# The second half of a depthwise convolution as folded products on the tensor engine, with idle matmuls in three gaps and new step orders

## Chip, cores and metric

The kernel runs on all eight cores of one Trainium2 chip. Each core works on two of the sixteen sequences of the batch, and nothing passes between the cores. The metric is the device time of the slowest core, in microseconds (us); for the kernel before it is the median of three runs. Engines are called PE (TensorE, matrix products), DVE (VectorE), ACT (ScalarE) and POOL (GpSimd); SP only issues DMA transfers.

## The reference, cut to what matters

```python
x = x + attention(layernorm(x), W_attn, W_proj)     # 16 heads, 64 landmarks, 6 rounds of an iterative inverse
x = x + ffn(layernorm(x), ...)                      # an FFT product, folded into one 128 x 128 matrix
x = x + mamba(layernorm(x), W_in, conv_w, conv_b, W_x, W_dt, b_dt, A_log, D, W_out)
x = x + ffn(layernorm(x), ...)

def mamba(x, ...):
    x_, res = split(x @ W_in)                       # 128 -> 256 and 256 channels
    x_conv = depthwise_conv4(pad(x_, 3)) + conv_b   # each channel by itself, four taps in time
    x_conv = silu(x_conv)
    delta, Bm, Cm = split(x_conv @ W_x)
    delta = softplus(delta @ W_dt + b_dt)
    y = selective_scan(x_conv, delta, -exp(A_log), Bm, Cm, D)
    return (y * silu(res)) @ W_out
```

x is 16 x 256 x 128, all in float32. A core has two sequences of 256 rows, called element 0 and element 1.

## The kernel before

Channels lie on the 128 partitions and time along the free dimension. The 256 inner channels of the Mamba block are two halves (d = 0 and d = 1) of 128.

Every engine has a list of steps written out by hand, `ORDER` (lines 42 to 85). A word such as `drive.4/0` is the step `drive`, its part 4, for element 0. Each engine works through its list strictly in that order; a step waits on semaphores for what it reads. So the order of the lists is the schedule, and a step that waits holds up all that stands behind it on its engine.

The steps that matter here, in the order in which one element passes through them:

- `square`, `cube` (PE, a group of 32 short matmuls each, line 502), `S`, `cube` (DVE) and `G` (POOL, line 1036): six rounds of the inverse. `L`, `LT`, `L_sums`, `L_values`: the last part of the attention.
- `proj` and `f` (PE), `proj`, `ffn1`, `stats`, `norm` (DVE, each pair with a short ACT step for 1/sqrt): projection, first FFN, layer norm. The sum of rows that ends the attention is `yT`, the normalised rows are `m_xn`.
- `norm` (PE transposes into bank 0, ACT copies them to `xpT`), `conv` (PE, line 591).
- `conv` (ACT, `v_exp`, line 893), `cut_v` (DVE), `v_gate` (ACT, Ln and Exp, lines 884 and 885), `u` (DVE, `silu_v`, line 1266): the convolved rows times their sigmoid.
- `delta`, `bc`, `res`, `x2T` (PE, with steps of the same names on ACT and DVE), `soft` (ACT and DVE, gives `delta` and `du`).
- `b` (PE), `drive` (DVE or PE), `decay` (ACT, line 943), `scan` (DVE, line 1328, one instruction of 2.3 us), `scan` (POOL, product with C, line 1051), `sum` (PE, line 691): the selective scan, eight parts for each element.

The convolution is made in two ways. For channels of half 0 PE uses weights `wconv` = `win` x tap, made once on POOL (`mamba_weights`, line 1009): four products, each with the rows shifted by one step in time, add up in bank 2 (line 599). For half 1 PE makes one plain product (line 596, bank 0), and DVE applies the four taps in `convolve` (line 1246): one `tensor_scalar` and three `scalar_tensor_tensor` of 128 x 256, each linked to the one before.

`keep_busy(dst, n)` (line 391) issues n matmuls of 128 x 512 bf16 on zeros whose result nobody reads. `IDLE` (line 34) says how many stand before which step: nine at the start and one more before `xn/0`.

Of the kernel before, what the change touches and what calls it, by code (L numbers as in the profile page):

```python
# [33 lines left out]
IDLE = {"x": (9, 0), "xn": (1, 0), "K": (0, 0), "N": (0, 0), "Y0": (0, 0), "square": (0,) * 2 * NITER,  # L34
        "cube": (0,) * 2 * NITER, "proj": (0, 0), "norm": (0, 0), "conv": (0, 0),
# [13 lines left out]
        xn/0 landmarks/0 xn/1 K/0 v/0 landmarks/1 N.0/0 N.1/0 v/1 K/1 N.0/1 NT.0/0 N.1/1 NT.1/0 sums/0 NT.0/1  # L49
        N_values/0 NT.1/1 sums/1 w/0 N_values/1 turn_weights/0 w/1 Y0/0 L.0/0 fold_back/0 Y0/1 fold_projections/0  # L50
        square.0/0 square.0/1 L.0/1 cube.0/0 cube.0/1 square.1/0 square.1/1 cube.1/0 cube.1/1 LT.0/0 square.2/0
        square.2/1 L.1/0 cube.2/0 cube.2/1 square.3/0 LT.0/1 square.3/1 cube.3/0 cube.3/1 square.4/0 L.1/1 square.4/1
        cube.4/0 LT.1/0 square.5/0 cube.4/1 cube.5/0 L_sums/0 L_values/0 square.5/1 proj/0 LT.1/1 f/0 cube.5/1
# [8 lines left out]
        L_sub.0/0 Yc.1/1 Yc.2/0 L_sub.0/1 LT.0/0 Yc.2/1 L_sub.1/0 Yc.3/0 Yc.3/1 LT.0/1 Yc.4/0 Yc.4/1 Yc.5/0 L_sub.1/1
        LT.1/0 L_sums/0 proj/0 LT.1/1 Yc.5/1 stats/0 L_sums/1 norm/0 fold_late/0 conv/0 v_gate/0 res/0 x2T/0 proj/1
        res_gate/0 delta/0 stats/1 soft/0 bc/0 norm/1 decay.0/0 conv/1 res/1 v_gate/1 duT/0 x2T/1 res_gate/1 decay.1/0
        delta/1 decay.2/0 bc/1 diag.2/0 soft/1 diag.1/1 decay.0/1 decay.3/0 duT/1 decay.1/1 diag.3/1 decay.2/1
        diag.4/0 decay.3/1 decay.4/0 diag.5/1 decay.4/1 decay.5/0 decay.5/1 diag.6/0 decay.6/0 decay.7/0 decay.6/1
# [8 lines left out]
        x/0 xn/0 x/1 pool/0 xn/1 landmarks/0 pool/1 K/0 landmarks/1 K_sum/0 N.0/0 N.1/0 K/1 N.0/1 NT.0/0 N.1/1 NT.1/0
        K_sum/1 NT.0/1 sums/0 NT.1/1 w/0 sums/1 w/1 Y0/0 L.0/0 Y0/1 L_sub.0/0 S.0/0 S.0/1 L.0/1 cube.0/0 cube.0/1
        S.1/0 S.1/1 cube.1/0 L_sub.0/1 cube.1/1 S.2/0 S.2/1 L.1/0 cube.2/0 L_sub.1/0 cube.2/1 S.3/0 S.3/1 cube.3/0
        cube.3/1 S.4/0 L.1/1 S.4/1 cube.4/0 L_sub.1/1 S.5/0 cube.4/1 cube.5/0 L_sums/0 L_values/0 S.5/1 proj/0 ffn1/0
# [1329 lines left out]
```

## Time and profile before

| what | value |
| --- | --- |
| median of 3 runs | 156.12 us (155.84 to 157.53) |
| profiled execution, its own time | 157.8 us |
| span of its slowest core (core 3) | 155.1 us |
| spans of the other cores | 151.6 to 154.9 us |
| PE / DVE / ACT / POOL busy on the page | 140.5 / 126.5 / 83.9 / 61.4 us |
| instructions | 3689 |

The page describes the slowest core. The profiled execution's time is 2.7 us more than the span of its slowest core. Four of the eight cores have a mean granted PE clock of 1.000 or close to it, the other four have less.

### The profile page before, as it was taken

The numbers are of one execution on the slowest core, as the hardware profiler recorded it, in microseconds if no ns is written. First come the engines' busy times: TensorE is split into PE (matmuls) and PEld (weight loads), VectorE is DVE, ScalarE is ACT, GpSimd is POOL, SyncE is SP. The second block draws the span as 40 slices with busy tenths as digits, with TensorE's granted clock in tenths as the row PEclk, the third lists the DMA queues.
The fourth block names the chain that finished last, engine by engine and source line by source line (L and its number), as shares of the span: only waits on it lengthen the run. The fifth ranks groups of instructions, "written<-read, shape, count | busy, mean of one in ns | idle before, by whom it ended". The sixth has DMA issues, their size and how long they took to land.

```text
span 154.9 us, 3689 instructions; the slowest of 8 cores (151.6 to 155.1 us)
## 1 busy us (share of the span) xinstructions
PE 140.5 (91%) x1484; PEld 101.9 (66%) x1484; DVE 126.5 (82%) x219; ACT 83.9 (54%) x203; POOL 61.4 (40%) x57
## 2 busy tenths in 40 slices
PE   6599999999999999999979786866999999999991
PEld 2288767777997988887767574535547546645781
DVE  0848997579777778668878789999999999999983
ACT  3334696313544551526388759999995798030011
POOL 8021309404367156101000000601999599896100
PEclk9959999999999999999999689999999999999999
DMA  5778300000000000000000180028345651000002
GB/s 106 157 186 145 69 2 4 4 2 4 0 4 4 4 0 4 4 4 0 4 0 0 22 225 31 0 61 246 92 82 61 120 129 34 0 0 0 0 0 68
DMA packets 8048, 7.28 MB, mean 47 GB/s; under 512 B 2496, under 2 KB 5728, under 8 KB 8032
## 3 DMA queue, kind: packets, MB, share of 16 engines
q1 hardware_dynamic: 7888, 6.99, 20.2%
q8 instruction: 11, 0.18, 0.5%
q10 hardware_dynamic: 144, 0.07, 0.2%
q14 instruction: 5, 0.04, 0.1%
HBM read 6.76 MB, written 0.29 MB: 46 GB/s over the span
## 4 chain that ended last, share of the span: by engine, by line
PE 70%; ACT 8%; DVE 7%; DMA 6%; issue 4%; POOL 3%; DVEq 0%; POOLq 0%
PE PS L502 18%; PE PS L691 14%; PE PS L657 5%; DMA c_ring<-c_dram 3%; POOL arena L1051 3%; PE PS L599 3%; PE PS L539 3%; PE PS L465 3%; PE PS L545 3%; PE PS L455 3%; PE PS L387 2%; ACT arena L943 2%; DMA xin<-in_L_attn_a_x 2%; PE PS L439 2%; PE PS L484 1%
## 5 line engine op out<-in xcount | busy, mean ns | idle before, releaser
L1051 POOL TENSOR_TENSOR arena<-arena,c_ring 128x1024 f32<-128x1024 f32 x15 | 35.0, 2360 | 36.9 <-DVE arena L1328 36.9
L1328 DVE TENSOR_TENSOR_SCAN arena<-arena,PS 128x1024 f32<-128x1024 f32 x16 | 35.9, 2276 | 0.1
L943 ACT ACTIVATE arena<-delta,negA 128x255 f32<-128x255 f32 x64 | 26.8, 494 | 9.7 <-DVE arena L1328 9.7
L502 PEld LDWEIGHTS PS<-work 64*64 64x64 f32 x832 | 27.3, 133 | 4.1 <-issue 3.4
L502 PE MATMUL PS<-work 64*64 64x72 f32 x832 | 29.3, 225 | 0.0
L691 PE MATMUL PS<-arena,tb 128*128 128x512 f32 x60 | 28.0, 599 | 0.9 <-POOL arena L1051 0.8
L1036 POOL TENSOR_TENSOR work<-work 128x576 f32<-128x576 f32 (+1 forms) x12 | 14.6, 1228 | 21.0 <-DVE work L1161 17.7
L691 PEld LDWEIGHTS PS<-arena,tb 128*128 128x128 f32 x60 | 10.8, 190 | 11.7 <-issue 8.5
L779 ACT ACTIVATE work<-work 128x576 f32<-128x576 f32 (+1 forms) x12 | 7.1, 605 | 11.2 <-DVE work L1169 11.2
L657 PE MATMUL PS<-arena 128*128 128x256 f32 x48 | 11.6, 385 | 1.4 <-DVE arena L1328 1.4
L787 ACT ACTIVATE chains<-mv,eps_c 128x2 f32<-128x2 f32 x8 | 2.4, 297 | 18.9 <-DVE mv L1072 18.9
L1312 DVE TENSOR_TENSOR PS<-PS,du 128x1024 f32<-128x1024 f32 x10 | 12.1, 1224 | 0.5
L657 PEld LDWEIGHTS PS<-arena 128*128 128x128 f32 x48 | 8.7, 190 | 4.7 <-issue 3.8
L1161 DVE SCALAR_TENSOR_TENSOR work<-work,PS 128x576 f32<-128x576 f32 x12 | 9.0, 751 | 2.8 <-PE PS L502 2.7
L1169 DVE SCALAR_TENSOR_TENSOR work<-PS,work 128x576 f32<-128x576 f32 x10 | 7.6, 756 | 2.3 <-POOL work L1036 1.3
L779 ACT ACTIVATE arena<-PS 128x512 f32<-128x512 f32 (+1 forms) x10 | 7.9, 789 | 0.5 <-PE PS L465 0.5
L779 ACT ACTIVATE arena<-tb,bT 128x128 f32<-128x128 f32 x24 | 7.6, 388 | 0.0
L856 ACT ACTIVATE arena<-arena 128x1024 f32<-128x1024 f32 x4 | 4.2, 1054 | 5.1 <-DVE arena L1192 5.1
L836 ACT ACTIVATE arena<-PS,nmaxN 128x256 f32<-128x256 f32 x16 | 6.3, 537 | 0.0
L1185 DVE TENSOR_REDUCE nmaxL<-PS 128x16 f32<-128x1024 f32 x4 | 4.9, 1225 | 1.4 <-PE PS L539 1.4
L1023 POOL TENSOR_TENSOR c_ring<-klu,tb 128x512 f32<-128x512 f32 x2 | 2.1, 1042 | 9.8 <-ACT klu L779 9.8
L672 PE MATMUL PS<-bcs,pick_s 128*128 128x256 bf16 x20 | 3.8, 274 | 1.8 <-DVE PS L1312 1.4
(184 smaller groups left out, 240.3 us busy)
## 6 DMA issues: line engine op xcount, KB each, us to landing
c_ring<-c_dram SPq DMA_DIRECT2D x16, 256.0 KB, 5.9
df<-in_dft SPq DMA_DIRECT2D x1, 320.0 KB, 3.1
xin<-in_L_attn_a_x SPq DMA_DIRECT2D x2, 128.0 KB, 3.2
win<-in_L_attn_b_W_in SPq DMA_DIRECT2D x1, 256.0 KB, 4.3
convw_b<-in_L_attn_b_conv_w SPq DMA_DIRECT2D x1, 256.0 KB, 5.1
xT<-in_xT SPq DMA_DIRECT2D x2, 128.0 KB, 3.6
out_x<-m_xn SPq DMA_DIRECT2D x2, 128.0 KB, 1.8
wqkv<-in_L_attn_a_W_attn SPq DMA_DIRECT2D x1, 192.0 KB, 4.1
```

Of the source, the lines that this page charges most:

```text
L502: mm = pe.matmul(pairs(b)[h, q, c0:ZC], lhs[b][h, q, 0:NL], rhs[b][h, q, c0:ZC], start=True, stop=True)
L657: mm = pe.matmul(banks(b, 2, 2)[:, d, :].rearrange("p (n t) -> p n t", t=T)[:, :, t * P:(t + 1) * P], duT[b][:, t, d * P:(d + 1) * P], dia ...
L691: mm = pe.matmul(bank(b, 0), ident, hc[b][:, k % 2, :, n, :], start=(k == 0 and n == 0), stop=(k == NU - 1 and n == NQ - 1))
L779: return act.activation(dst, src, ACT.Copy, scale=scale)
L836: ins = act.activation(EN[b][:, 4 * s + 2 * j + i, :], bank(b, 2 * j + s)[:, i * T:(i + 1) * T], ACT.Exp, bias=nmaxN[b][:, 4 * j + n:4 * j ...
L943: ins = act.activation(dA[b][:, k % 2, d, n, 1:T], delta[b][:, d, 1:T], ACT.Exp, scale=negA[:, d, NQ * k + n:NQ * k + n + 1])
L1036: pool.tensor_tensor(Gz[b][:, :, c0:ZC], Gz[b][:, :, c0:ZC], Sz[b][:, :, c0:ZC], ALU.subtract).then_inc(E["G_ready"][b], 1)
L1051: pool.tensor_tensor(hc[b][:, k % 2].rearrange("p d n t -> p d (n t)"), hst[b][:, k % 2].rearrange("p d n t -> p d (n t)"), c_ring[b][:, k ...
L1161: dve.scalar_tensor_tensor(out=Sz[b][:, :, :], in0=Yz[b][:, :, :], scalar=Y_IN_S, in1=pairs(b)[:, :, 0:ZC], op0=ALU.mult, op1=ALU.add).the ...
L1169: dve.scalar_tensor_tensor(out=Yz[b][:, :, :], in0=pairs(b)[:, :, 0:ZC], scalar=SS_IN_Y, in1=Gz[b][:, :, :], op0=ALU.mult, op1=ALU.add).th ...
L1312: dve.tensor_tensor(driven(b), bank(b, 1).rearrange("p (n t) -> p n t", t=T).unsqueeze(1) .broadcast_to([P, DT, NQ, T]), du[b][:, :, :].un ...
L1328: dve.tensor_tensor_scan(flat(hst[b][:, k % 2]), flat(dA[b][:, k % 2]), flat(driven(b)), 0.0, ALU.mult, ALU.add).then_inc(E["h_ready"][b], 1)
```

## The change

For half 1 the plain product and DVE's four instructions go. `wconv` becomes twice as wide (one POOL multiplication of 128 x 1024 in place of 128 x 512), the DMA that spreads the taps over the partitions brings 256 channels instead of 128, and the small DMA for `taps` goes. PE makes eight shifted products for each element in place of four and a plain one, all into bank 2. ACT takes both exponentials from bank 2 with the bias folded in, and DVE's `silu_v` reads both halves from bank 2. `delta` on PE loses its wait for `conv1_ready`. `ym` shares the memory of `spe`.

Idle matmuls: `x` ten in place of nine, a new one in front of `landmarks/0`, and three in front of the transposes of `norm/1`.

The lists of PE, ACT, POOL and DVE are new. In the first stretch both elements' `x` and `xn` stand ahead of `pool/0` and `landmarks/0`. POOL's `mamba_weights` moves from ahead of all `G` to between `G.3/1` and `G.4/0`. Towards the end of the inverse the steps of element 0 stand earlier. In the Mamba part `L_values/1`, `proj/1` and `f/1` stand behind `conv/0` on PE and `bc/0` ahead of `delta/0`; on DVE all of element 1's rows up to `norm/1` stand between `u/0` and `delta/0`. From `drive.0/1` on DVE's list is the one of before.

```diff
-IDLE = {"x": (9, 0), "xn": (1, 0), "K": (0, 0), ... "norm": (0, 0), "conv": (0, 0),
+IDLE = {"x": (10, 0), "xn": (1, 0), "pool": (1, 0), "K": (0, 0), ... "norm": (0, 3), "conv": (0, 0),
...
     "PE": """
...
-        square.4/1 cube.4/0 LT.1/0 square.5/0 cube.4/1 cube.5/0 L_sums/0 L_values/0 square.5/1 proj/0 LT.1/1 f/0 cube.5/1
-        L_sums/1 L_values/1 norm/0 fold_late/0 conv/0 proj/1 res/0 x2T/0 f/1 delta/0 bc/0 norm/1 conv/1 res/1 x2T/1
-        b.0/0 duT/0 b.1/0 delta/1 bc/1 b.3/0 sum.0/0 b.0/1 duT/1 drive.2/0 drive.1/1
+        cube.4/0 LT.1/0 square.5/0 square.4/1 cube.5/0 L_sums/0 L_values/0 cube.4/1 proj/0 f/0 LT.1/1 square.5/1
+        L_sums/1 cube.5/1 norm/0 x2T/0 conv/0 fold_late/0 L_values/1 res/0 proj/1 f/1 bc/0 delta/0 norm/1 x2T/1
+        conv/1 res/1 b.0/0 duT/0 b.1/0 delta/1 bc/1 sum.0/0 b.0/1 duT/1 b.3/0 drive.2/0 drive.1/1
...
     "ACT": """
...
-        L_sums/1 norm/0 fold_late/0 conv/0 v_gate/0 res/0 x2T/0 proj/1
-        res_gate/0 delta/0 stats/1 soft/0 bc/0 norm/1 decay.0/0 conv/1 res/1 v_gate/1 duT/0 x2T/1 res_gate/1 decay.1/0
+        norm/0 L_sums/1 x2T/0 conv/0 fold_late/0 v_gate/0 proj/1 bc/0 stats/1
+        res/0 delta/0 norm/1 x2T/1 soft/0 res_gate/0 decay.0/0 conv/1 res/1 v_gate/1 duT/0 res_gate/1 decay.1/0
...
     "POOL": """
-        landmarks/0 landmarks/1 K_sum/0 K_sum/1 pickers/0 mamba_weights/0 G.0/0 ... G.3/1 G.4/0 G.4/1 G.5/0
+        landmarks/0 K_sum/0 pickers/0 landmarks/1 K_sum/1 G.0/0 ... G.3/1 mamba_weights/0 G.4/0 G.5/0 G.4/1
...
     "DVE": """
-        x/0 xn/0 x/1 pool/0 xn/1 landmarks/0 pool/1
+        x/0 x/1 xn/0 xn/1 pool/0 landmarks/0 pool/1
...
-        S.5/1 proj/0 ffn1/0 stats/0 cube.5/1 norm/0 L_sums/1 L_values/1 conv/0 cut_v/0 proj/1 u/0 cut_res/0
-        ffn1/1 stats/1 sres/0 delta/0 norm/1 soft/0 conv/1 bc/0 cut_v/1 cut_res/1 drive.0/0 u/1 scan.0/0
+        cube.4/1 proj/0 ffn1/0 stats/0 S.5/1 norm/0 cube.5/1 L_sums/1 cut_v/0 L_values/1 u/0 proj/1 ffn1/1
+        stats/1 norm/1 delta/0 cut_res/0 soft/0 bc/0 sres/0 cut_v/1 drive.0/0 cut_res/1 u/1 scan.0/0
...
             def conv(b, _):
...
-                pe.matmul(bank(b, 0)[:, 0:KC - 1 + T], win[:, P:DI], xpT[b][:, :], start=True, stop=True
-                          ).then_inc(S["v1_ps"], 1)
-                for k in range(KC):
-                    mm = pe.matmul(bank(b, 2)[:, 0:T], wconv[:, k, :], xpT[b][:, k:k + T],
-                                   start=(k == 0), stop=(k == KC - 1))
+                for d in range(DT):
+                    for k in range(KC):
+                        mm = pe.matmul(bank(b, 2)[:, d * T:(d + 1) * T], wconv[:, k, d * P:(d + 1) * P],
+                                       xpT[b][:, k:k + T], start=(k == 0), stop=(k == KC - 1))
...
             def landmarks_k_q(b, _):
+                if b == 0:
+                    keep_busy(bank(1, 2), IDLE["pool"][b])
...
             def v_exp(b, _):
-                act.activation(vgate[b][:, 0, :], bank(b, 2)[:, 0:T], ACT.Exp, scale=-1.0, bias=nconvb[:, 0:1])
-                act.wait_ge(S["conv1_ready"], b + 1)
-                act.activation(vgate[b][:, 1, :], conv1[b][:, :], ACT.Exp, scale=-1.0).then_inc(S["ve_ready"], 1)
+                for d in range(DT):
+                    ins = act.activation(vgate[b][:, d, :], bank(b, 2)[:, d * T:(d + 1) * T], ACT.Exp, scale=-1.0,
+                                         bias=nconvb[:, d:d + 1])
+                ins.then_inc(S["ve_ready"], 1)
...
-            def convolve(b, _):        # DVE: tensor_scalar, then three scalar_tensor_tensor, all 128 x 256
...
             def silu_v(b, _):
-                dve.tensor_tensor(u[b][:, 1, :], conv1[b][:, :], vgate[b][:, 1, :], ALU.mult).then_inc(S["u_ready"], 1)
+                # both halves: scalar_tensor_tensor from bank 2, (bank + convb) * vgate
```

## Rows read from the trace of the kernel before

**Rows 1.** Page, part 1: busy time of each engine, core 3.

```profile
PE 140.5 (91%) x1484; PEld 101.9 (66%) x1484; DVE 126.5 (82%) x219; ACT 83.9 (54%) x203; POOL 61.4 (40%) x57
```

**Rows 2.** Span and mean granted PE clock of each core.

```profile
core 0: 153.1 us, clock 0.989
core 1: 152.2 us, clock 1.000
...
core 3: 155.1 us, clock 0.977
...
core 6: 151.7 us, clock 1.000
```

**Rows 3.** Stages of core 0: length, busy PE, PEld, DVE, ACT, POOL, clock, DMA.

```profile
82.00:84.00 2.00, 1.21 (x11) 1.09 (x10) 1.61 (x8) 1.87 (x7) 0.00 (x0) 1.00 0.00 0
...
86.00:88.00 2.00, 2.00 (x7) 1.55 (x6) 1.72 (x4) 0.34 (x1) 0.00 (x0) 0.50 0.53 98
```

**Rows 4.** Stages of core 3, same columns.

```profile
5.00:10.00 5.00, 3.33 (x15) 2.51 (x15) 3.42 (x15) 1.60 (x7) 1.04 (x1) 0.79 0.82 170
```

**Rows 5.** Timeline of core 6, PE: start, duration, line and operation.

```profile
1.19 4.45 PE L394 MATMUL PS<-idle 128*128 128x512 bf16 x10 [1.19 <-DVE one_c L1366]
...
35.79 6.57 PE L502 MATMUL PS<-work 64*64 64x72 f32 x192
...
62.97 1.07 PE L552 MATMUL PS<-arena,heads_one 128*32 128x256 f32 x16
...
72.02 0.44 PE L380 MATMUL PS<-tb,m_xn 128*128 128x128 f32 x2
...
72.98 0.68 PE L596 MATMUL PS<-xpT,win 128*128 128x259 f32 x2
73.49 1.89 PE L599 MATMUL PS<-xpT,wconv 128*128 128x256 f32 x8
75.22 0.61 PE L572 MATMUL PS<-tb,xT 128*128 128x128 f32 x4
...
84.68 0.68 PE L596 MATMUL PS<-xpT,win 128*128 128x259 f32 x2 [0.56 <-ACT xpT L779]
...
90.65 0.39 PE L672 MATMUL PS<-bcs,pick_s 128*128 128x256 bf16 x2 [0.98 <-DVE PS L1312]
```

**Rows 6.** Timeline of core 6, DVE.

```profile
73.77 0.55 DVE L1250 TENSOR_SCALAR conv<-PS,taps,convb 128x256 f32<-128x256 f32 x1 [0.43 <-PE PS L596]
74.35 1.52 DVE L1253 SCALAR_TENSOR_TENSOR conv<-PS,taps,conv 128x256 f32<-128x256 f32 x3
...
78.30 0.48 DVE L1268 SCALAR_TENSOR_TENSOR u<-PS,convb,work 128x256 f32<-128x256 f32 x1 [0.53 <-ACT work L885]
78.70 0.41 DVE L1270 TENSOR_TENSOR u<-conv,work 128x256 f32<-128x256 f32 x1
...
83.02 0.60 DVE L1092 TENSOR_SCALAR m_xn<-x,mv,rs 128x128 f32<-128x128 f32 x2
...
88.70 0.74 DVE L1244 TENSOR_SCALAR work<-work 128x512 f32<-128x512 f32 x2
...
90.56 0.48 DVE L1268 SCALAR_TENSOR_TENSOR u<-PS,convb,work 128x256 f32<-128x256 f32 x1
...
91.30 2.28 DVE L1328 TENSOR_TENSOR_SCAN arena<-arena,PS 128x1024 f32<-128x1024 f32 x1
```

**Rows 7.** Timeline of core 6, ACT: exponentials of the convolution, element 0, 1.

```profile
75.42 0.47 ACT L895 ACTIVATE work<-PS,nconvb 128x256 f32<-128x256 f32 x1 [2.09 <-PE PS L599]
...
87.12 0.47 ACT L895 ACTIVATE work<-PS,nconvb 128x256 f32<-128x256 f32 x1 [0.98 <-PE PS L599]
```

**Rows 8.** Timeline of core 6, POOL: the folded weights; a pair of `G`.

```profile
24.37 1.27 POOL L1011 TENSOR_TENSOR wconv<-convw_b,win 128x512 f32<-128x512 f32 x1
...
34.99 2.77 POOL L1036 TENSOR_TENSOR work<-work 128x576 f32<-128x576 f32 x2 [8.15 <-DVE work L1161]
```

**Rows 9.** Timeline of core 3, PE: the products of `conv/1` at a lowered clock.

```profile
87.68 2.97 PE L599 MATMUL PS<-xpT,wconv 128*128 128x256 f32 x8
```

More of the change, by code:

```diff
@@ L32 @@
 SLOTS = 4
-IDLE = {"x": (9, 0), "xn": (1, 0), "K": (0, 0), "N": (0, 0), "Y0": (0, 0), "square": (0,) * 2 * NITER,
-        "cube": (0,) * 2 * NITER, "proj": (0, 0), "norm": (0, 0), "conv": (0, 0),
+IDLE = {"x": (10, 0), "xn": (1, 0), "pool": (1, 0), "K": (0, 0), "N": (0, 0), "Y0": (0, 0), "square": (0,) * 2 * NITER,
+        "cube": (0,) * 2 * NITER, "proj": (0, 0), "norm": (0, 3), "conv": (0, 0),
         "delta": (0, 0), "b": (0, 0)}
@@ L48 @@
     "PE": """
[L49 to L53, printed above, removed]
@@ new lines @@
+        N_values/0 NT.1/1 w/0 sums/1 N_values/1 turn_weights/0 w/1 Y0/0 L.0/0 Y0/1 square.0/0 square.0/1 fold_back/0
+        cube.0/0 cube.0/1 square.1/0 square.1/1 fold_projections/0 cube.1/0 cube.1/1 L.0/1 square.2/0 square.2/1
+        cube.2/0 cube.2/1 LT.0/0 square.3/0 square.3/1 cube.3/0 L.1/0 LT.0/1 square.4/0 cube.3/1 L.1/1 cube.4/0 LT.1/0
+        square.5/0 square.4/1 cube.5/0 L_sums/0 L_values/0 cube.4/1 proj/0 f/0 LT.1/1 square.5/1 L_sums/1 cube.5/1
+        norm/0 x2T/0 conv/0 fold_late/0 L_values/1 res/0 proj/1 f/1 bc/0 delta/0 norm/1 x2T/1 conv/1 res/1 b.0/0 duT/0
@@ L62 @@
[L62 to L66 removed]
+        rstd0/0 rstd0/1 xn/0 xn/1 landmarks/0 q/0 v/0 K_exp/0 q/1 landmarks/1 v/1 N.0/0 N.1/0 NT.0/0 K_exp/1 N.0/1
@@ new lines @@
+        NT.1/0 N.1/1 NT.0/1 w/0 NT.1/1 w/1 turn_weights/0 Yc.0/0 Yc.0/1 Yc.1/0 Yc.1/1 fold_back/0 fold_projections/0
+        Yc.2/0 L_sub.0/0 Yc.2/1 Yc.3/0 L_sub.0/1 Yc.3/1 LT.0/0 LT.0/1 Yc.4/0 L_sub.1/0 LT.1/0 Yc.5/0 Yc.4/1 L_sums/0
+        L_sub.1/1 Yc.5/1 proj/0 LT.1/1 stats/0 norm/0 L_sums/1 x2T/0 conv/0 fold_late/0 v_gate/0 proj/1 bc/0 stats/1
+        res/0 delta/0 norm/1 x2T/1 soft/0 res_gate/0 decay.0/0 conv/1 res/1 v_gate/1 duT/0 res_gate/1 decay.1/0
+        delta/1 decay.2/0 bc/1 diag.2/0 soft/1 diag.1/1 decay.0/1 decay.1/1 duT/1 decay.3/0 decay.4/0 decay.2/1
@@ L73 @@
+        scan.2/1 scan.3/1 scan.4/0 scan.5/0 scan.4/1 scan.6/0 scan.7/0 scan.5/1 scan.6/1
     """,
     "DVE": """
[L75 to L78, printed above, removed]
@@ L79 @@
-        stats/0 cube.5/1 norm/0 L_sums/1 L_values/1 conv/0 cut_v/0 proj/1 u/0 cut_res/0 ffn1/1 stats/1 sres/0 delta/0
-        norm/1 soft/0 conv/1 bc/0 cut_v/1 cut_res/1 drive.0/0 u/1 scan.0/0 drive.1/0 sres/1 scan.1/0 delta/1 bc/1
-        soft/1 drive.0/1 scan.0/1 scan.2/0 scan.1/1 drive.3/0 drive.2/1 scan.3/0 scan.2/1 scan.4/0 scan.3/1 drive.5/0
+        x/0 x/1 xn/0 xn/1 pool/0 landmarks/0 pool/1 K/0 landmarks/1 K_sum/0 N.0/0 N.1/0 K/1 N.0/1 N.1/1 NT.0/0 NT.1/0
+        K_sum/1 NT.0/1 NT.1/1 sums/0 w/0 sums/1 w/1 Y0/0 L.0/0 Y0/1 S.0/0 S.0/1 cube.0/0 cube.0/1 S.1/0 S.1/1
@@ new lines @@
+        L_sub.0/0 cube.1/0 cube.1/1 L.0/1 S.2/0 S.2/1 L_sub.0/1 cube.2/0 cube.2/1 S.3/0 S.3/1 cube.3/0 L.1/0 L_sub.1/0
+        S.4/0 cube.3/1 cube.4/0 L.1/1 S.5/0 S.4/1 cube.5/0 L_sub.1/1 L_sums/0 L_values/0 cube.4/1 proj/0 ffn1/0
+        stats/0 S.5/1 norm/0 cube.5/1 L_sums/1 cut_v/0 L_values/1 u/0 proj/1 ffn1/1 stats/1 norm/1 delta/0 cut_res/0
+        soft/0 bc/0 sres/0 cut_v/1 drive.0/0 cut_res/1 u/1 scan.0/0 drive.1/0 sres/1 scan.1/0 delta/1 bc/1 soft/1
+        drive.0/1 scan.0/1 scan.2/0 scan.1/1 drive.3/0 drive.2/1 scan.3/0 scan.2/1 scan.4/0 scan.3/1 drive.5/0
```

54 lines of the change are left out of this document (20 added, 34 removed).

## Prediction

> **What bounds the kernel now.** I read the spans of the cores first [rows 2]. The time is that of the slowest core, and the cores run the same program on the same schedule, so their spread is not work: core 6 needs 151.7 us, core 1 152.2, core 0 153.1 and core 3 155.1, and the longer ones are those with less granted clock. The stages show where. On core 0 PE is busy for only 1.21 of 2 us from 82 to 84, and from 86 to 88 its clock is at the lower level, 1.2 GHz [rows 3]. Core 3 has the same and a second one near 5 to 10 us, after a stage in which PE was busy for two thirds of the time [rows 4]. So one lowered stretch costs 153.1 − 151.7 = 1.4 us, and both cost 3.4. The profiled execution took 157.8 us with a span of 155.1, so 2.7 us lie around the span; the median 156.12 then stands for a slowest core of about 153.4 us, one with a single lowered stretch. A core with neither ends at 151.7 to 152.2.
>
> I then read one undisturbed core, core 6, engine by engine. Up to 75 us its PE never stops: six groups of `square` and `cube` take 6.57 us, 1.09 each [rows 5], and the next instruction stands right behind. From `scan.0/0` at 91.3 us [rows 6] DVE never stops until the last scans. Between the two neither is full: a chain passes through PE, ACT and DVE in turn. The convolution lies in that stretch. What the change is worth is decided by when `scan.0/0` can start, as DVE's list behind it is almost unchanged.
>
> **What goes.** DVE loses 0.55 + 1.52 = 2.07 us for each element, 4.1 us together [rows 6]; `u` gains 0.07 each, as its second half becomes the 0.48 us form in place of 0.41 [rows 6], so 4.0 us net. If DVE were the bound between 66 and 91 us that would be the gain. It is not: the first of the four instructions stood behind 0.43 us of waiting for PE, and the exponentials waited not for DVE but for PE's last shifted product [rows 6, 7].
>
> **What comes on PE.** The plain product began at 72.98, the four shifted ones at 73.49, and what follows them at 75.22 [rows 5]: 0.51 for the one, 1.73 for the four. Eight take 3.46, so PE does 3.46 − 2.24 = 1.22 us more for each element, and both halves of the exponential wait for the end of them. The two exponentials cost what they did. Below I follow the chain on core 6.
>
> 1. Inverse, first part. PE is full, and a new order of the same work does not shorten it. Both `x` and `xn` ahead of `pool/0` and one idle matmul hold `landmarks/0` back by some 0.8 us, but `xn/1` (0.6 us) is then already done; I take +0.1. Bounds, from what DVE and PE wait in that part: −0.6 to +0.6.
> 2. POOL's `mamba_weights` now sits between `G.3/1` and `G.4/0`. Its first product took 1.27 us for 512 elements [rows 8], now at most 2.5, and about 1.2 more for the rest. By my count of that stretch DVE has 3.9 us of other steps between `S.3/1` and `S.4/0`, `G.3/1` needs 1.4 of them [rows 8], and `G.4/0` ends at about the time its `cube.4/0` ends on PE. I take 0; bound +1.
> 3. `L_sums/0` began at 62.97 [rows 5]. One group less stands ahead of it (`cube.4/1` moved behind), so it begins 1.09 earlier: 61.95 with step 1.
> 4. From `L_sums/0` to the transposes of `norm/0` took 72.02 − 62.97 = 9.05 us [rows 5], a chain of ACT and DVE for `yT`, the projection, the FFN and the norm. The new lists leave it whole: `S.5/1` fits into a wait for ACT, and `f/0` waits for less. Again 9.05, so 71.0.
> 5. 0.96 us later the convolution starts, and 3.46 + 0.2 us later it is done; before, the exponentials began at 75.42 [rows 7], now at 75.6. `u/0` began 2.88 us later, at 78.3 [rows 6]; now at 78.5. The 1.1 us won in step 3 are spent on the wider convolution.
> 6. From `u/0` to `scan.0/0` were 91.3 − 78.3 = 13.0 us [rows 6]. On the way lies `norm/1`, whose `m_xn` was done at 83.62 [rows 6], 5.3 us after `u/0`; in the new list `proj/1`, `ffn1/1`, `stats/1` and `norm/1` follow `u/0` without a gap except for ACT's 1/sqrt, which makes 5.4. Transposes and copy take as long as before, and `conv/1` takes 1.22 more. Its exponentials began at 87.12 and `u/1` at 90.56, 3.44 later, of which 0.6 was the cut waiting behind `bc/0` until 88.70 [rows 6, 7]; that wait goes. So 13.0 + 0.1 + 1.22 − 0.6 + 0.07 = 13.8, and `scan.0/0` at 92.3.
> 7. Three idle matmuls stand before `norm/1`. At the start of the kernel ten of them took 4.45 us, 0.44 each [rows 5]; the 256-column bf16 pair at 90.65 took 0.39 with its tail [rows 5], which makes 0.2 to 0.4 for 512 columns at the higher clock. `delta/0` ends on PE about 0.8 us before `m_xn` is ready. Three at 0.22 are covered by that; at 0.44 they would push `norm/1` by 0.5. I take 0, the row nearer in time.
>
> Sum: an undisturbed core gains and loses −1.1 + 0.1 + 1.22 (`conv/0`) + 0.1 + 1.22 − 0.6 + 0.07 = +1.0 us. Most of DVE's 4.0 us becomes waiting: about 3 us between `L_sums/1` and `cut_v/0`, as `L_values/1` and `proj/1` now stand behind `conv/0` on PE, and 1.1 before `u/0`. Bounds of the terms: −1.5 to +2.
>
> **The clock.** PE's gaps between 78 and 85 us close: in the new list `f/1`, `bc/0`, `delta/0`, the idle matmuls, `norm/1` and the eight products follow each other almost without a gap. The start gets two more idle matmuls, and the gap before `xn/0` shrinks. So I expect no lowered stretch on most cores. Then the slowest core is like core 1 of before, 152.2, plus 1.0, and with 2.7 around it 155.9 us. Against the median that is 1.2 us won on the clock and 1.0 lost on the schedule. One per cent (1.6 us) is about what a measurement of this kernel can tell from no change, so this is no change.
>
> The Trainium skill (TensorE: Matmul & The Clock Gate, section "Why this matters for your kernels") says to avoid idle gaps of TensorE in mid-kernel, as the clock then falls back to half. The fall of core 0 behind its thinly busy stage agrees [rows 3].
>
> **Rivals.**
>
> - *The freed DVE time is given back.* If my chain has slack that I count as needed (the exponentials, the ACT steps between `u/0` and `norm/1`), `scan.0/0` comes earlier. For: DVE is busy 82% of the span [rows 1] and is the engine of the whole second half. Against: the waits of the four instructions show PE ahead of them. All 4.0 us returned would give 152.2 − 4.0 + 2.7 = 150.9; if only the 1.22 us of both convolutions are covered by slack, the shift is 1.0 − 2.44 = −1.4 and the time 153.5. I put this rival there, as it needs the smaller error.
> - *The clock still falls, now on a longer convolution.* The end on the other side. Core 3's four products of `conv/1` took 2.97 us at the low clock against 1.89 [rows 5, 9], 2.8 from start to start in place of 1.73. Eight of them would take 5.6 in place of 3.46, +2.15 us, and all of `u/1` and `scan.0/0` waits. It decides when the granted clock of any core is below 1 within the stretch of `conv/1`. Then 152.2 + 1.0 + 2.15 + 2.7 = 158.1. For: four of the eight cores had it there. Against: the gaps in front are closed. If the idle matmuls simply do nothing and the old price of 1.4 stays, the time is 157.3.
> - *PE is the bound everywhere.* Then its 2.44 us count in full, nothing is won by the earlier steps of element 0, and an undisturbed core ends at 154.6, with 2.7 at 157.3. For: PE is busy 91% [rows 1]. Against: PE waits on core 6 before `conv/1` for 0.56 us and before `b.1/0` for 0.98 [rows 5].
>
> The last is what a page's rule would say: the Trainium skill (Perfetto Trace Analysis, section "Identifying the Most-Contended Engine") has one improve the engine with the highest occupancy, and this change moves work onto it. The stage of the second half, where DVE is full and PE is not, does not agree.
>
> **How the numbers follow.** Chances: forecast 0.42, given back 0.30, clock 0.18, PE bound 0.10. The forecast's own range is 154.4 to 157.4. The range must hold 8 in 10 of all: it reaches down to 153.2, just past the second case's value, and up to 158.3, just past the third's. Faster by over 1% (below 154.6): 0.28 of the second case and 0.05 of the first, 0.33. Slower (above 157.7): 0.13 of the clock case, 0.07 of the tails, 0.20. The rest, 0.47, is within 1%.
>
> **What would show it.** In the changed profile of an undisturbed core: `L_sums/0` near 62 us; the shifted products 3.5 us long; the exponentials of element 0 at 75.6; DVE waiting about 3 us before `cut_v/0`; `scan.0/0` at 92.3 and the span 152.7; granted clock 1.00 between 80 and 90 us on all cores. A `scan.0/0` before 91 would mean the given-back case; a clock under 1 there the third. I would be most wrong if `conv/1` were not on the way to `scan.0/0` at all.

## The result, and the profile after

The changed kernel takes 158.41 us, median of 20 runs (157.25 to 165.78); the kernel before, run beside it, takes 157.44 (20 runs, 155.75 to 163.22). The ratio is 1.0067, with a 95% interval from 1.0036 to 1.0098: a little slower, by about 1.05 us. The forecast was 155.9 us, no change, with a range up to 158.3. Part of the miss in the absolute time is the yardstick: the median before was 156.12 over three runs and is 1.3 us more over twenty. The ratio leaves that out: forecast 155.9 / 156.12 = 0.9986, measured 1.0067. Executions in which the cores of a die are slowed together, or whose time is over 1.5% above the fastest of their kernel, count neither in the ratios nor in the table that ends the experiments.

The profiled execution took 160.72 us with a span of 158.9. First the spans and mean granted clocks of its cores, to be held against [rows 2]:

```profile
core 0: 153.3 us, clock 0.997
core 1: 155.2 us, clock 0.989
core 2: 155.0 us, clock 1.000
core 3: 153.5 us, clock 1.000
core 4: 158.9 us, clock 0.968
core 5: 153.0 us, clock 1.000
core 6: 153.0 us, clock 1.000
core 7: 157.1 us, clock 0.978
```

The page's first part, which answers to [rows 1] but is of core 4:

```profile
PE 146.1 (92%) x1500; PEld 105.9 (67%) x1501; DVE 122.9 (77%) x211; ACT 84.1 (53%) x203; POOL 62.4 (39%) x57
```

DVE is busy for 122.9 us in place of 126.5 and its share fell from 82% to 77%, and the kernel is no faster for it. The spans say two things. Core 6, undisturbed in both, went from 151.7 to 153.0 us: that is the schedule. And the longest is still well above the shortest, though PE's gaps near 84 us were to be closed: that is the clock, and one core (2) is late at full clock.

**The schedule.** The timeline of core 6 after, PE, answers to [rows 5] (start, duration, line and operation, then idle time ahead of it):

```profile
61.99 1.07 PE L548 MATMUL PS<-arena,heads_one 128*32 128x256 f32 x16
...
71.22 0.44 PE L376 MATMUL PS<-tb,m_xn 128*128 128x128 f32 x2
...
72.17 3.69 PE L594 MATMUL PS<-xpT,wconv 128*128 128x256 f32 x16 [0.30 <-issue]
75.70 0.61 PE L745 MATMUL PS<-ffnM,turned 128*128 128x128 f32 x4
...
83.48 0.81 PE L390 MATMUL PS<-idle 128*128 128x512 bf16 x3
84.24 0.44 PE L376 MATMUL PS<-tb,m_xn 128*128 128x128 f32 x2
...
91.47 0.39 PE L666 MATMUL PS<-bcs,pick_s 128*128 128x256 bf16 x2 [1.01 <-DVE PS L1297]
92.67 1.99 PE L617 MATMUL PS<-u,wxdt 128*128 128x256 f32 x8 [0.81 <-DVE u L1252]
```

DVE, ACT and POOL of the same core, answering to [rows 6 to 8]:

```profile
76.84 0.43 DVE L1241 TENSOR_SCALAR work<-work 128x512 f32<-128x512 f32 x1 [3.13 <-ACT work L892]
...
78.72 0.88 DVE L1252 SCALAR_TENSOR_TENSOR u<-PS,convb,work 128x256 f32<-128x256 f32 x2 [0.92 <-ACT work L881]
...
83.58 0.60 DVE L1089 TENSOR_SCALAR m_xn<-x,mv,rs 128x128 f32<-128x128 f32 x2
...
91.73 0.88 DVE L1252 SCALAR_TENSOR_TENSOR u<-PS,convb,work 128x256 f32<-128x256 f32 x2
92.53 2.28 DVE L1313 TENSOR_TENSOR_SCAN arena<-arena,PS 128x1024 f32<-128x1024 f32 x1
```

```profile
75.90 0.84 ACT L892 ACTIVATE work<-PS,nconvb 128x256 f32<-128x256 f32 x2 [2.84 <-PE PS L594]
```

```profile
52.73 2.38 POOL L1008 TENSOR_TENSOR wconv<-convw_b,win 128x1024 f32<-128x1024 f32 x1
```

DVE's four instructions are gone, and 3.13 us of waiting stand ahead of `cut_v/0` and 0.92 ahead of `u/0`. All of DVE's waits on core 6 from 60 us to `scan.0/0` add up to 8.3 us after and 4.8 before, 3.5 us more: most of the 4.0 us that DVE was relieved of became waiting. The exponentials wait for PE's product until 75.90, and `scan.0/0` begins at 92.53 where it began at 91.30. From there on the undisturbed cores of both kernels need 51.2 us to the start of `hc.7/1`, DVE's product with C behind the last scan, so the shift arrives at the end.

**The clock.** The stages of core 7 after (columns as in [rows 3]):

```profile
90.00:92.00 2.00, 0.99 (x9) 0.62 (x7) 1.63 (x3) 1.95 (x4) 0.00 (x0) 1.00 0.48 183
92.00:94.00 2.00, 1.19 (x6) 0.83 (x7) 2.00 (x4) 1.97 (x5) 0.00 (x0) 1.00 0.00 0
94.00:96.00 2.00, 2.00 (x7) 1.45 (x6) 1.87 (x2) 1.57 (x4) 0.59 (x1) 0.51 0.00 0
```

No core has a lowered clock between 84 and 90 us any more (before: three). But core 7 falls to the lower level, 1.2 GHz, at 94, right behind the next thin place of PE, the waits for `b.1/0` and `delta/1` that the first fence shows; core 1 does the same, and core 7 falls once more from 111 to 115. And core 4 has it at the start, from 8 to 20 us:

```profile
6.00:8.00 2.00, 0.66 (x4) 0.42 (x4) 1.72 (x12) 0.63 (x3) 0.00 (x0) 1.00 0.84 204
8.00:10.00 2.00, 1.76 (x10) 1.73 (x11) 0.70 (x3) 0.82 (x3) 0.00 (x0) 0.77 0.81 198
10.00:12.00 2.00, 2.00 (x8) 1.17 (x9) 0.84 (x2) 0.79 (x3) 1.04 (x1) 0.50 0.69 132
...
18.00:20.00 2.00, 2.00 (x14) 1.47 (x12) 0.74 (x1) 0.02 (x1) 2.00 (x3) 0.67 0.07 23
```

From its first landmark product (8.95) to the first transposes of the inverse (22.76) core 4 needs 13.8 us, core 6 9.0: 4.8 us lost, and so the slowest core.

### The profile page after: what moved, and what is told of

It is laid out like the page before. It is cut to its first block, busy times and chain, and to the rows that moved or that the text cites. A ratio compares the mean times of both kernels' runs of the same rounds, so it can differ in the third digit from the quotient of the medians.

```text
span 158.9 us, 3709 instructions; the slowest of 8 cores (153.0 to 158.9 us)
## 1 busy us (share of the span) xinstructions
PE 146.1 (92%) x1500; PEld 105.9 (67%) x1501; DVE 122.9 (77%) x211; ACT 84.1 (53%) x203; POOL 62.4 (39%) x57
## 4 chain that ended last, share of the span: by engine, by line
PE 73%; DVE 7%; ACT 6%; issue 6%; DMA 5%; POOL 2%; SPq 0%; DVEq 0%; POOLq 0%
PE PS L498 18%; PE PS L685 12%; PE PS L594 5%; PE PS L651 3%; PE PS L451 3%; PE PS L383 3%; DVE arena L1313 3%; PE PS L535 3%; PE PS L461 3%; DMA xin<-in_L_attn_a_x 3%; PE PS L541 2%; PE PS L548 2%; DMA c_ring<-c_dram 2%; ACT arena L940 2%; PE PS L435 2%
## 5 line engine op out<-in xcount | busy, mean ns | idle before, releaser
L594 PE MATMUL PS<-xpT,wconv 128*128 128x256 f32 x32 | 7.4, 383 | 0.6 <-ACT xpT L775 0.3
L1025 POOL TENSOR_TENSOR work<-work,rsumK 128x512 f32<-128x512 f32 x2 | 2.1, 1043 | 13.2 <-DVE rsumK L1128 13.2
L594 PEld LDWEIGHTS PS<-xpT,wconv 128*128 128x128 f32 x32 | 5.9, 189 | 1.8 <-issue 1.1
L1115 DVE TENSOR_REDUCE nmaxN<-PS 128x4 f32<-128x1024 f32 x4 | 4.8, 1220 | 2.8 <-PE PS L451 2.8
L390 PE MATMUL PS<-idle 128*128 128x512 bf16 x14 | 5.7, 567 | 1.2 <-DVE one_c L1351 1.2
```

The lines of the kernel that those rows point to most:

```text
L594: mm = pe.matmul(bank(b, 2)[:, d * T:(d + 1) * T], wconv[:, k, d * P:(d + 1) * P], xpT[b][:, k:k + T], start=(k == 0), stop=(k == KC - 1))
```

## The experiments

Two numbers are read from each kernel beside its ratio. The *lead* is the time from a core's first layer-norm statistics on DVE to its `scan.0/0`, on an undisturbed core, one without a lowered stage up to there; it leaves out when the input arrived. Before it is 91.30 − 3.50 = 87.8 us, after 92.53 − 3.53 = 89.0. And for the clock, the number of the eight cores whose stages show the lower level at the start (before 20 us), between 84 and 90, and between 90 and 98. A number in brackets counts cores whose clock column reads 1.00 at the start and whose first landmark products nevertheless took 0.95 us or more, where others take 0.55 to 0.67; e5 shows one in detail. All are of the one profiled execution of each kernel, so a difference of one or two cores in a row says little by itself.

| kernel | ratio to before (95%) | lead, us | start | 84–90 | 90–98 |
| --- | --- | --- | --- | --- | --- |
| before | 1 | 87.8 | 2 | 3 | 1 |
| after | 1.0067 (1.0036 to 1.0098) | 89.0 | 1 | 0 | 2 |
| e1 after, old idles | 1.0245 (1.0138 to 1.0351) | 88.8 | 3 (+2) | 0 | 2 |
| e2 before, new idles | 0.9977 (0.9897 to 1.0058) | 87.8 | 0 | 0 | 2 |
| e3 products, old orders and idles | none | 89.9 | 0 | 1 | 5 |
| e4 element 0 back on DVE | 0.9957 (0.9909 to 1.0005) | 87.8 | 1 (+3) | 0 | 2 |
| e5 after, old start | 1.0205 (1.0006 to 1.0404) | 88.8 | 1 (+1) | 0 | 2 |
| e6 e4 with old start | 0.9944 (0.9869 to 1.0020) | 87.5 | 1 | 0 | 1 |
| e7 C rows early | none | 89.0 | 1 (+1) | 0 | 5 |
| e8 after, next gap filled | 1.0031 (0.9983 to 1.0078) | 89.0 | 2 | 0 | 0 |
| e9 e6, all gaps filled | 0.9817 (0.9708 to 0.9925) | 87.5 | 0 (+1) | 0 | 0 |
| e10 before, all gaps filled | 0.9798 (0.9702 to 0.9894) | 87.8 | 0 | 0 | 0 |
| e11 after, old start, all gaps filled | none | 88.8 | 0 | 0 | 0 |

Not counted: cores 2 and 3 of e11 show a clock of 0.81, neither of the two levels, from 90 us to the end.

**e1: the idle matmuls alone, taken out of the changed kernel.**

```diff
-IDLE = {"x": (10, 0), "xn": (1, 0), "pool": (1, 0), ... "norm": (0, 3), ...
+IDLE = {"x": (9, 0), "xn": (1, 0), "pool": (0, 0), ... "norm": (0, 0), ...
```

> The changed kernel with the idle matmuls of before (nine and one at the start, none before landmarks/0, none before norm/1). Theory A, my prediction's: the new idle matmuls keep the granted clock up near 84 us and at the start. Then without them some cores show the lower clock in one of these places again and the time is about 1.2 us above the changed kernel (ratio to before about 1.015). Theory B: in the new order PE is full there anyway and the slowest core is set elsewhere (behind scan.0/0, where cores 1 and 7 of the changed kernel show the lower clock from 94 to 98 us, and at the start). Then the time is within 0.3 us of the changed kernel (ratio about 1.005) and scan.0/0 of an undisturbed core is 0.1 to 0.3 us earlier than 92.5.

Median 160.31 us, ratio 1.0245. No core fell between 84 and 90 without the three idle matmuls of `norm/1` either: in the new list real work fills more of that place (on core 7 of e1 PE is busy for 1.46 and 1.59 of 2 us in the two stages from 82 to 86; on core 0 of before 1.21 [rows 3] and 1.44). What the new idle matmuls are worth in this kernel lies at the start. Cores 1, 2 and 6 have the low clock there, cores 0 and 5 the long first products (0.95 us) with the column at 1.00, and core 1 answers to core 4 of after, with 13.8 us from landmarks to inverse:

```profile
6.00:8.00 2.00, 1.10 (x8) 0.86 (x9) 1.70 (x8) 0.38 (x1) 0.00 (x0) 1.00 0.86 277
8.00:10.00 2.00, 2.00 (x9) 1.82 (x8) 0.92 (x2) 0.61 (x2) 0.52 (x1) 0.50 0.80 143
```

**e2: the idle matmuls alone, put into the kernel before** (ten at the start, three ahead of `norm/1`).

> The kernel before, with its own orders and its own convolution, and ten idle matmuls at the start in place of nine and three before norm/1. Theory A: the lowered stretch at 84 to 88 us, which four of eight cores had, goes; ratio to before about 0.992 (1.2 us less). Theory B: the slowest core is set by other things in most executions; ratio between 0.997 and 1.003.

Ratio 0.9977, not to be told from 1. The falls at 84 to 90 are gone (three cores before, none now), yet cores 2 and 5 have them at 91 to 96, where before had one core. Over the executions the cores with a mean clock below 0.993 go from 4.8 of eight to 2.3, but the longest core stays, 154.0 us for 154.1. Here the idle matmuls do what they are for at their own gap, and the gaps that are left still catch the core that sets the time.

**e3: the eight products alone, with before's orders and idle matmuls** (DVE's `conv` steps dropped from its list).

> Only the second half of the convolution as folded products: the orders and idle matmuls of before, DVE's two convolution steps left out of its list. By the chain of the prediction both elements' 1.22 us lie on the way to scan.0/0, and nothing is won in front: conv/0 +1.2, conv/1 between +0.6 and +1.2. scan.0/0 of an undisturbed core near 93 to 93.7 (before 91.3), ratio 1.010 to 1.016. If instead the DVE time that is freed counts, scan.0/0 is at or before 91.3 and the ratio at or under 1.000. Against the changed kernel's 92.5 it says what the new orders give back.

Median 163.76 us, all runs between 159.89 and 165.62; no ratio came of it. The lead is 89.9, 2.1 us more than before: of the 2.44 us added on PE nearly all arrives. The new orders of the changed kernel give back 0.9 of it. Core 7 has the low clock within `conv/1` and shows its price:

```profile
73.56 3.69 PE L594 MATMUL PS<-xpT,wconv 128*128 128x256 f32 x16
...
86.49 5.38 PE L594 MATMUL PS<-xpT,wconv 128*128 128x256 f32 x16 [0.56 <-ACT xpT L775]
```

1.69 us more for the products, and `scan.0/0` 1.7 later than its lead would have it.

**e4: half 1 of element 0 back on DVE, element 1 left on PE**, in the changed kernel's orders with the old step between `cube.5/1` and `cut_v/0`; `L_sums/1` moves behind `cut_v/0` with it.

```diff
-        stats/0 S.5/1 norm/0 cube.5/1 L_sums/1 cut_v/0 L_values/1 u/0
+        stats/0 S.5/1 norm/0 cube.5/1 conv/0 cut_v/0 L_sums/1 L_values/1 u/0
...
-                for d in range(DT):
+                if b == 0:
+                    pe.matmul(bank(b, 0)[:, 0:KC - 1 + T], win[:, P:DI], xpT[b][:, :], start=True, stop=True
+                              ).then_inc(S["v1_ps"], 1)
+                for d in range(1 if b == 0 else DT):
```

> The changed kernel with the old way for element 0 alone: one plain product on PE and DVE's four instructions, put between cube.5/1 and cut_v/0, where the changed kernel's DVE waits some 3 us; element 1 stays folded. If conv/0's eight products lie on the way, the exponentials of element 0 come 1.2 us earlier (74.7 in place of 75.9) and scan.0/0 0.9 to 1.3 earlier than 92.5; ratio to before about 1.000. If the time is set by DVE's load, it gets 2 us slower instead (ratio 1.02).

Ratio 0.9957, against after's 1.0067. The lead is 87.8 again. DVE's timeline on core 2, where after has the 3.13 us of waiting:

```profile
72.93 0.55 DVE L1253 TENSOR_SCALAR conv<-PS,taps,convb 128x256 f32<-128x256 f32 x1 [1.16 <-PE PS L589]
73.51 1.52 DVE L1256 SCALAR_TENSOR_TENSOR conv<-PS,taps,conv 128x256 f32<-128x256 f32 x3
75.52 0.43 DVE L1247 TENSOR_SCALAR work<-work 128x512 f32<-128x512 f32 x1 [0.48 <-ACT work L895]
```

`cut_v/0` begins 1.3 us earlier than after, with DVE doing 2.07 us more. This is element 0's price: 1.2 us, the size of the forecast's 1.22. That `L_sums/1` moved too can hardly be part of it, as in after it stood ahead of the 3.13 us of waiting.

**e5: the start of the kernel before** (`x/1` and `xn/1` behind `xn/0` and `landmarks/0` again, nine idle matmuls, none ahead of `landmarks/0`), all else as after.

> The changed kernel with the start of before: xn/0 ahead of x/1 on DVE, landmarks/0 ahead of xn/1 on PE and ACT, nine idle matmuls, none before landmarks/0; the rest, norm/1's three idle matmuls too, as changed. Theory A: putting both x and xn in front costs an undisturbed core 0.1 us only, but makes every core wait for the second x transfer and thins out PE before 9 us, which lowers the clock on some cores; then the slowest core gains 1 to 2 us: ratio to before 0.995 to 1.002, and no core is more than 9.3 us from landmarks/0 to the first transposes of N. Theory B: the start does not matter; ratio as the changed kernel's, 1.007, and the slowest core is set behind scan.0/0.

Ratio 1.0205; going back to the old start was no gain. The lead of an undisturbed core falls by only 0.2. Cores 2 and 5 lost 4.6 and 4.8 us at the start (leads 93.4 and 93.6). On core 2 the stages show the low clock. On core 5 they show 1.00 throughout, and its PE timeline tells another story:

```profile
1.19 4.45 PE L367 MATMUL PS<-idle 128*128 128x512 bf16 x10 [1.19 <-DVE one_c L1328]
6.26 1.12 PE L376 MATMUL PS<-tb,a_xn 128*128 128x128 f32 x4 [0.62 <-DVE a_xn L1066]
...
8.86 1.17 PE L390 MATMUL PS<-a_xT,wqkv 128*128 128x256 f32 x2
```

The same two groups on core 0 of the same execution:

```profile
5.72 0.66 PE L376 MATMUL PS<-tb,a_xn 128*128 128x128 f32 x4
...
7.45 0.65 PE L390 MATMUL PS<-a_xT,wqkv 128*128 128x256 f32 x2
```

Core 5 takes 1.7 to 1.8 times as long in each, although the clock's column reads 1.00. The second of the two takes the same 1.17 us on core 4 of after, where the column shows the fall.

e5 has the old order and the old idle matmuls, e1 the new order and the old idle matmuls, and their ratios can't be told apart. So the ratios show that the start's idle matmuls are worth something in the new order (e1 against after), not what the order costs. The profiled executions say a little more: with the new order of the start (after, e1, e4, e7, e8) 14 of 40 cores run at the lower rate at the start, with the old one (all others) 6 of 64.

**e6: e4 with the start of e5.**

> Both edits: the start of before, and DVE's four instructions for element 0 in its gap. If the two causes add, an undisturbed core ends at 151.6 to 151.9 like before, and the slowest as in the run with the old start less 1.2 us: ratio 0.985 to 0.995. If the second half's slowest cores decide alone, the ratio is that of the run with the old start.

Ratio 0.9944, the shortest lead so far (87.5) and still two cores that fall, which are the slowest: core 3 (154.0 us, low clock at 8 to 12) and core 7 (153.2, at 91 to 95 and 101 to 105); the rest end at 151.4 to 152.0.

**e7: the first four C rows of element 1 fetched from element 0's**, to take the wait for their transfer away; the output of element 1 is then not the reference's. It tests core 2 of after, which was late at full clock. There POOL waited for a transfer, where on core 6 it waited for DVE:

```profile
107.92 13.93 POOL L1048 TENSOR_TENSOR arena<-arena,c_ring 128x1024 f32<-128x1024 f32 x6 [9.70 <-DMA c_ring<-c_dram]
```

```profile
105.72 13.96 POOL L1048 TENSOR_TENSOR arena<-arena,c_ring 128x1024 f32<-128x1024 f32 x6 [8.48 <-DVE arena L1313]
```

> The changed kernel, but the first four C rows of element 1 are fetched from element 0's, right behind them, so they are there some 10 us before POOL asks for them (the output of element 1 is then not the reference's). Theory A: the slow cores behind scan.0/0 come from POOL waiting for that transfer (9.7 and 10.7 us on cores 2 and 7 of the changed kernel), then sum.0/1 on PE and the products behind it: no core takes more than 51.5 us from scan.0/0 to hc.7/1 (now 51.2 to 54.8) unless its clock is lowered; ratio to before 1.000 to 1.003. Theory B: the lowered clock is all: the stretch stays up to 2 us and more above 51.2 on some cores with the lower clock, ratio about 1.007.

Median 160.36, no ratio. From `scan.0/0` to the last scan step the eight cores need 52.9, 51.2, 51.6, 51.6, 51.2, 51.2, 52.8 and 51.9 us. Every one that is over 51.2 has lowered stages; none of the three cores (1, 4 and 5) without a lowered stage behind `scan.0/0` is late. After had one such late core (core 2, 52.24), and cores of the same type, with POOL waiting for the transfer, stand in e5 (cores 1 and 6, 51.6 and 52.5), e8 (cores 5 and 7, 52.4 each) and e10 (core 3, 51.8). So the transfer accounts for that type, worth 0.4 to 1.3 us. It can also add to falls: core 7 of after fell twice, waited for the transfer too (10.67 us) and needed 54.8 us, while the two cores of e7 that fell twice needed 52.9 and 52.8.

**e8: four idle matmuls ahead of `b.1/0` and four ahead of `delta/1`**, where after's next gap is.

```diff
-        "delta": (0, 0), "b": (0, 0)}
+        "delta": (0, 4), "b": (0, 0)}
...
             def pick_b(b, k):
...
+                    if (b, k) == (0, 1):
+                        keep_busy(bank(1, 0), 4)
                     pe.wait_ge(E["dBu_ready"][b], done[-1] + 1)
```

> The changed kernel with four idle matmuls before b.1/0 and four before delta/1, in the gaps of PE of 1.0 and 0.8 us in front of 92.5 us. Theory A: these gaps are what the closed ones of 78 to 85 us turned into; filled, no core shows the lower clock from 94 to 98 us (two of eight now), and the slowest core is up to 1 us faster: ratio 0.998 to 1.004. Theory B: no effect, 1.007.

No core falls between 90 and 98. Core 1's PE shows the gap filled:

```profile
90.39 1.03 PE L390 MATMUL PS<-idle 128*128 128x512 bf16 x4
91.57 0.39 PE L668 MATMUL PS<-bcs,pick_s 128*128 128x256 bf16 x2 [0.15 <-DVE PS L1299]
91.80 1.03 PE L390 MATMUL PS<-idle 128*128 128x512 bf16 x4
92.77 1.99 PE L617 MATMUL PS<-u,wxdt 128*128 128x256 f32 x8
```

Core 2 has a lead of 89.0 as in after, so they cost next to nothing. Zero of 8 cores; the kernels with the same order there and the gap open (after, e1, e5, e7) have 11 of 32. Yet the ratio is 1.0031, as the start still catches cores 0 and 7 (8 to 12 us, spans 155.6 and 156.6).

**e9, e10, e11: the same idle matmuls in all gaps** (start ten, two ahead of `landmarks/0`, three ahead of `norm/1`, four ahead of `b.1/0`, four ahead of `delta/1`), on e6, on the kernel before, and on the changed kernel with the old start.

```diff
-IDLE = {"x": (9, 0), "xn": (1, 0), ... "norm": (0, 0), "conv": (0, 0),
-        "delta": (0, 0), "b": (0, 0)}
+IDLE = {"x": (10, 0), "xn": (1, 0), "pool": (2, 0), ... "norm": (0, 3), "conv": (0, 0),
+        "delta": (0, 4), "b": (0, 0)}
```

> The kernel with the old start and DVE's four instructions for element 0 again, and idle matmuls in all thin places: ten and one at the start, two before landmarks/0, three before norm/1, four before b.1/0 and four before delta/1. Theory: time above an undisturbed core is only PE running at its lower rate, either kept from the start on or fallen behind a gap. Then all cores end within 1 us of an undisturbed 151.5, and the ratio to before is 0.975 to 0.988. If the losses come from transfers and not from the clock, some cores still take over 52 us from scan.0/0 to hc.7/1 at full clock, and the ratio is that of the run with the old start and DVE for element 0, 0.994.

> The kernel before, its own orders and convolution, with the same idle matmuls in the same places. If the gaps alone are the cause of the slow cores, this gains almost as much as the former: ratio 0.978 to 0.990, no core with a lowered stretch before 150 us. If filling one gap only moves the fall to a later one, as three idle matmuls before norm/1 did, cores show the lower clock somewhere behind 100 us and the ratio stays at 0.995 to 1.003.

> The same idle matmuls and the old start on the changed kernel, both elements' convolution folded. Against the first run of this call it is the price of the eight products for element 0 with the clock held: 1.2 us, ratio 0.983 to 0.996. If the gaps of PE no longer matter once PE has more work, no difference between the two.

e10 is the kernel before with nothing but 14 idle matmuls more, and no kernel here is faster: 154.26 us, ratio 0.9798; e9's 0.9817 can't be told from it. Before 150 us no core falls in it. Core 4, its stages at the place where core 4 of before fell:

```profile
90.00:92.00 2.00, 1.88 (x11) 0.77 (x10) 2.00 (x4) 1.97 (x5) 0.00 (x0) 1.00 0.49 186
92.00:94.00 2.00, 2.00 (x11) 1.73 (x10) 1.99 (x1) 1.97 (x5) 0.00 (x0) 1.00 0.02 6
```

and that core before:

```profile
90.00:92.00 2.00, 0.53 (x5) 0.15 (x3) 2.00 (x4) 1.97 (x5) 0.00 (x0) 0.92 0.40 157
92.00:94.00 2.00, 2.00 (x5) 1.64 (x6) 2.00 (x1) 1.97 (x5) 0.00 (x0) 0.50 0.53 204
```

e9 is at 0.9817 with a lead 0.3 us shorter than e10's, so the convolution of element 1 on PE together with the new orders gains 0.3 us on the chain and nothing that the ratios can tell. It had been expected that all its cores would end within 1 us of 151.5. Seven do; core 3 ends at 153.9. It started late (first statistics at 4.66 us, on core 1 at 3.42), and its PE runs at the lower rate until about 10 us with the column at 1.00, in spite of the idle matmuls:

```profile
6.96 1.12 PE L380 MATMUL PS<-tb,a_xn 128*128 128x128 f32 x4 [0.89 <-DVE a_xn L1082]
...
8.72 1.05 PE L388 MATMUL PS<-xpool,wqkv 128*128 128x64 f32 x4
```

e11 gave no ratio; its shortest cores end at 152.7 where e9's end at 151.4, which is once more the price of element 0's products (1.2 by e4), now with all gaps filled.

Set over the executions that count for the ratios, with the mean of the shortest and of the longest core:

| kernel | shortest | longest | time − longest | cores with mean clock below 0.993 |
| --- | --- | --- | --- | --- |
| before (beside e1 to e4; e5 to e8; e9 to e11) | 151.6 | 154.1; 154.8; 154.9 | 2.2 to 2.5 | 3.6 to 4.8 of 8 |
| after | 153.0 | 156.1 | 1.8 | 3.6 of 8 |
| e8 | 153.0 | 155.7 | 1.8 | 0.9 of 8 |
| e10 | 151.7 | 152.5 | 1.8 | 0 of 8 |

The change did not lower the number of slowed cores clearly. e10 takes it to zero and brings the longest core down to 0.8 us above the shortest.

## Why the prediction was wrong

*Step 1, inverse, first part:* +0.1 forecast, +0.2 measured. Landmarks begin 0.7 us later on core 6, and `Y0/0` at 28.38 against 28.17. e5 gets the 0.2 back. Right as a sum. What was missed is a risk: with both `xn` behind both transfers PE is thin at 6 to 8 us, and a late second transfer widens that (cores 1 and 4 of after reach their landmark products 5 us after their first statistics, core 6 4.3).

*Step 2, POOL:* `wconv` took 2.38 us (at most 2.5 forecast) and delayed nothing.

*Steps 3 and 4:* `L_sums/0` at 61.99 (forecast 61.95, though 62.97 − 1.09 + 0.1 is 61.98), `norm/0` at 71.22 (71.0).

*Step 5:* exponentials at 75.90 (75.6), with 3.53 us from the first of the eight products to what follows them (3.46); `u/0` at 78.72 (78.5). e4 isolates the term of `conv/0`: 1.2 us.

*Step 6:* from `u/0` to `scan.0/0` 13.81 us (13.8), `scan.0/0` at 92.53 (92.3).

*Step 7:* three idle matmuls took 0.81 us, 0.27 each, and `norm/1` followed 0.06 us behind `m_xn`: no cost, as taken.

*Sum:* undisturbed core +1.0 forecast, +1.3 measured (span 153.0 for 151.7). DVE's waits were 3.13 and 0.92 us for 3 and 1.1. Here the reasoning held; the 0.3 us come from the chain up to `norm/0` (0.2) and the eight products (0.1).

*The clock* is the step that failed. It said that no lowered stretch would be left on most cores and that 1.2 us would be won by it; the slowest core was put at 153.2 us, half a microsecond above the shortest, and it came to 156.1, 3.1 above the shortest. It had the mechanism of one gap right: at 84 to 90 us none of eight cores falls, in e2 with the idle matmuls alone and in after (there even without them, e1). It took that gap, and the start, for the only places. The 0.98 us wait ahead of `b.1/0` on core 6 stood in [rows 5], and the prediction counted four cores of before with a low clock in the stretch of `conv/1` where it was three: the fourth, core 4, fell behind that wait, at 91 to 95, and its stages were not drawn on. In after two cores fell there, and e8, with that place filled, has none. And the start was expected to improve by two idle matmuls. Without them the change is at 1.0245 (e1), so they are needed, and with them core 4 still fell; that the new order of `x`, `xn` and `landmarks` makes the start worse is likely (14 of 40 cores against 6 of 64) and not settled by a ratio. The forecast also had no term for POOL's wait for the C rows, which made core 2 late by 1 us at full clock.

The clock term measured: −1.2 forecast, and nothing won. The longest core is 3.1 us above the shortest after the change and was 2.5 to 3.3 above it before. The ratio's +1.05 us is the schedule's 1.3 less what lies around the span, 1.8 in place of 2.2 to 2.5, with about 0.3 left over; why the part around the span became shorter is open.

The 2.7 us around the span, taken from one execution, were 1.8 in the changed kernel. So the parts are 153.0 + 3.1 + 1.8 = 157.9, the mean of the executions in the table (the median of all twenty is 158.41), against 152.7 + 0.5 + 2.7 = 155.9. The 2.7 was too much by 0.9 and hid a part of the miss: that the total came no further off is luck.

*The rivals.* The freed DVE time was not given back: the lead would have fallen. PE as the bound came closer than its chance of 0.10 said: with the old orders (e3) 2.1 of its 2.44 us arrive. What softened it in the changed kernel is the order, which starts element 0 a microsecond earlier. The case of the clock within `conv/1` gave a time of 158.1, near the measured one, but not by its mechanism: no core of after has a low clock there. e3's core 7 has, and pays 1.7 us where 2.15 were forecast.

The Trainium skill (Perfetto Trace Analysis, section "Identifying the Most-Contended Engine"), which the prediction cited for its last rival, takes the highest occupancy as the mark of the engine to optimize, but has the headroom of TensorE judged by the work done against its peak and by the share of its weight loads, not by matmul busy time. Weight loads are 66% here [rows 1], under DVE's 82%, so by that measure the engine to relieve was DVE. It got 4 us of relief, and the undisturbed core became 1.3 us longer; the measurement decides.

The Trainium skill (TensorE: Matmul & The Clock Gate, section "Why this matters for your kernels") asks for no idle gaps of TensorE between bursts of matmuls in mid-kernel, and puts the fall down to a stretch of idleness. The prediction cited it for the one gap that it saw closed. The direction agrees with e10, where with the thin stretches filled no core falls before 150 us. The falls themselves came without such an idle stretch: the waits ahead of that on core 7 of after were 1.01 and 0.81 us, with work between them. There the measurement decides.

Not settled: why after, e8 and e1 differ from run to run in how many cores the start catches, beyond the time at which the second input transfer lands; and whether e7's five cores between 92 and 98 are chance or come of the earlier transfers.

## What to carry to other kernels

Where some cores are slower than others at the same program, look at the stages of all cores for lowered clock, list every thin stretch of PE, and fill all of them at once: the slowest of eight cores sets the time, so filling some of them left it where it was (e2), and filling all took 2% off (e10). Moving work from DVE to PE pays only where DVE is what the next step waits for; here the chain ran through PE, and 4 us less on DVE became 3.5 us more of waiting. And a median of three runs can lie 1.3 us from that of twenty, so forecast the ratio first.

## What the runs showed of the hardware

- PE can run at the lower rate at the start while its clock column reads 1.00: e5's core 5 does its first groups in 1.12 and 1.17 us instead of 0.66 and 0.65 and loses 4.8 us. Seven more cores, in e1, e4, e7 and e9, show it for a shorter time. The durations tell it, the column does not.
- A stretch of low clock at the start is short or long: 4 us on cores 2 and 3 of before [rows 4], 11 us on core 4 of after, and from the same moment (7 us) 4 us on core 2 of e1 and 11 us on core 2 of e5.
- Falls come without a single long wait. On core 7 of after PE was busy for 0.99 and 1.19 of 2 us in the stages ahead, and its waits there are 1.01 and 0.81 us. Core 6 runs the same list with the same two waits and did not fall.
- Idle matmuls of 128 x 512 bf16 took 0.44 us each in the first microseconds and 0.26 to 0.27 later.
